# Layer-1 attention: later chunks projected inside a pair, the row of block 0 behind a pair's tiles, twelve parts of projections kept for the row's two items

**Profile.** The page is one execution under the profiler, slowest core; times in us unless marked ns, Lnnn a source line. Parts: engine busy times, 40 slices in busy tenths (PEclk is TensorE's granted clock), DMA queues, the critical chain, the costliest instruction groups (busy, mean ns, idle before and its releaser), DMA issues. The chain is left out here.

```text
span 1791.9 us, 32649 instructions; the slowest of 8 cores (1782.3 to 1791.9 us)
## 1 busy us (share of the span) xinstructions
PE 1661.3 (93%) x10787; PEld 777.5 (43%) x10940; DVE 1178.0 (66%) x2095; ACT 881.7 (49%) x1949; POOL 119.1 (7%) x221
## 2 busy tenths in 40 slices
PE   5899999889999999999999899887989999899999
PEld 2344444334444444444454444433434443454444
DVE  3677766564555655556688888887867888872542
ACT  2556666641110001112228788787858878751321
POOL 1000000000000001100001111101510000000000
PEclk9899999999999999999999999997999999999999
DMA  9400000219777669983007788984144232333241
GB/s 203 106 1 1 2 1 1 37 39 233 220 199 230 208 202 241 250 246 73 1 8 107 108 116 118 128 121 75 32 136 135 71 83 74 103 130 119 94 141 48
DMA packets 190546, 198.95 MB, mean 111 GB/s; under 512 B 125104, under 2 KB 165168, under 8 KB 180016
## 3 DMA queue, kind: packets, MB, share of 16 engines
q1 hardware_dynamic: 174080, 164.21, 33.5%
q0 software_dynamic: 16304, 32.64, 12.7%
HBM read 166.53 MB, written 33.55 MB: 112 GB/s over the span
## 5 line engine op out<-in xcount | busy, mean ns | idle before, releaser
L843 PE MATMUL banks<-lnT,wgu 128*128 128x512 bf16 x1474 | 327.0, 382 | 7.5 <-DVE f0hT L956 3.9
L1747 PE MATMUL banks<-q1T,t 128*128 128x512 bf16 (+1 forms) x1066 | 220.1, 361 | 12.6 <-DVE g1a L1902 9.4
L843 PEld LDWEIGHTS banks<-lnT,wgu 128*128 128x128 bf16 x1504 | 147.8, 98 | 185.5 <-issue 11.1
L907 ACT ACTIVATE f0si<-banks 128x1024 bf16<-128x1024 f32 x48 | 49.2, 1024 | 363.1 <-PE banks L843 347.5
L1773 PE MATMUL banks<-g1t,q1T 128*128 128x512 fp8e4 x896 | 193.6, 379 | 0.0
L1747 PEld LDWEIGHTS banks<-q1T,t 128*128 128x128 fp8e4 x1088 | 97.5, 97 | 134.5 <-issue 25.3
L1773 PEld LDWEIGHTS banks<-g1t,q1T 128*128 128x128 bf16 x896 | 87.7, 98 | 105.7
L1275 PE MATMUL banks<-lnT,wqk 128*128 128x512 bf16 x463 | 126.5, 382 | 5.0 <-issue 2.2
L956 DVE TENSOR_TENSOR f0hT<-f0si,banks 128x1024 bf16<-128x1024 bf16 x48 | 58.5, 1220 | 106.2 <-PE banks L843 101.5
L1426 ACT ACTIVATE a1pp<-banks,a1nm 128x192 bf16<-128x192 f32 x248 | 103.3, 429 | 43.6 <-DVE a1nm L1517 26.6
L533 ACT ACTIVATE a0bq<-banks,a0qb 128x1024 bf16<-128x1024 f32 (+3 forms) x128 | 97.0, 790 | 53.0 <-PE banks L428 52.5
(11 more groups left out here) (240 smaller groups left out, 2841.3 us busy)
## 6 DMA issues: line engine op xcount, KB each, us to landing
f0wst<-g1w_d SPq DMA_DIRECT2D x64, 1024.0 KB, 6.0
q1T<-hs_scr SPq DMA_DIRECT2D x7, 2048.0 KB, 9.9
hs_scr<-g1hsp SPq DMA_DIRECT2D x26, 512.0 KB, 3.3
wgu<-f0wgu_d POOLq DMA_DIRECT2D x24, 512.0 KB, 7.8
xs<-x SPq DMA_DIRECT2D x8, 1024.0 KB, 11.7
t_scr<-f0wt SPq DMA_DIRECT2D x32, 256.0 KB, 4.0
xo<-xs SPq DMA_DIRECT2D x16, 512.0 KB, 8.8
g1t<-t_scr SPq DMA_DIRECT2D x1, 4096.0 KB, 24.2
```

What stands on the lines that cost most here:

```text
L843: mm = t.matmul(R[:, k % 4, 512 * n2:512 * (n2 + 1)], wgu[:, cc % 3, x, j, :], lnT[:, j, t0 + 512 * n2:t0 + 512 * (n2 + 1)], start=(j == 0 ...
L1747: mm = t.matmul(hc[:, n % 2, a:b], t1[:, (c + 16) % NC, j, :], q1T[:, j, a:b], start=(j == 0), stop=(j == ND - 1))
```

**Starting point.**

| what | before |
|---|---|
| time, median of 3 runs | 1795.17 us (1791.59 to 1796.01) |
| profiled execution, its own time | 1793.59 us |
| span of its slowest core (core 0) | 1791.9 us |
| spans of the eight cores | 1782.3 to 1791.9 us |
| granted TensorE clock, mean per core | 0.983 to 0.988 |
| TensorE busy, share of the span | 1661.3 us, 93% |
| VectorE busy | 1178.0 us, 66% |
| ScalarE busy | 881.7 us, 49% |
| GpSimd busy | 119.1 us, 7% |

**Task.**

```python
x = x + _L0_attn_ref(_layernorm(x), ...)
x = x + _L0_ffn_ref(_layernorm(x), ...)
x = x + _L1_attn_ref(_layernorm(x), Wq, bq, Wk, bk, Wv, bv, Wo, bo, global_indices=[0, 31])
x = x + _L1_ffn_ref(_layernorm(x), ...)

def _L1_attn_ref(x, ...):
    q, k, v = proj(Wq, bq), proj(Wk, bk), proj(Wv, bv)          # (b, h, n, dh)
    row_scores = einsum('bhgqd,bhkd->bhgqk', gq, k) * scale      # the global blocks' queries, all keys
    out_rows = einsum('bhgqk,bhkd->bhgqd', softmax(row_scores), v)
    kw, vw = [previous, own, next block] of k, v
    out_local = softmax(qb @ kw * scale) @ vw
    out_gk = softmax(qb @ keys of the global blocks * scale) @ their values
    final = out_local + out_gk
    final[global blocks] = out_rows
    return final @ Wo.T + bo
```

**Change tried.** The prologue keeps eight projections of the first pair (q0, k0, v0, k3, v7, v1, v2, k1). The others (q1, k2, q2, q3, v3 to v6) are laid inside the pair that uses them, so that every pair from 0 to 6 holds twelve projections and pair 7 four. The row's two items stand behind the sixteen tiles of a pair, and in pair 7 between tile 7 and tile 8; of a pair's 48 parts of projections twelve are kept for the row's two items, three at each of their four places. In pair 7 `finish` begins at the eighth item, pauses for the items 14 and 15 counted from 0 (i = last + 14 and last + 15), and goes on. Fourteen of the sixteen additions of `bo` are done in the last phase of layer 0, behind the norm of their tile; two stay in the prologue. Waits, buffers of the row and the loads of weights follow the new order.

```diff
--- before.py
+++ after.py
@@ -704,6 +704,9 @@
             + [("tern", 1, i) for i in range(F0_W)])
 
 
+F0_BIAS = {5: (0, 1, 2), 6: (3, 4), 7: (5, 6), 8: (7,), 9: (8,), 10: (9,), 11: (10,), 12: (11,), 13: (12,), 15: (13,)}
+
+
 def f0_order():
 
 
@@ -972,6 +975,10 @@
                                 v.tensor_scalar(cs[:, x, :], cw[:, :, x], tsc[:, 0, 0:1], None, ALU.mult)
                     elif it[0] == "Y":
                         norm_dve_apply(v, N, xs, lsc, it[1], it[1])
+                        for ti in F0_BIAS.get(it[1], ()):
+                            if ti == 0:
+                                v.wait_ge(l_c, 64)
+                            v.tensor_tensor(xs[:, ti, :], xs[:, ti, :], bo[:, :], ALU.add)
                     elif it[0] == "D":
                         _, ph, ti = it
                         d = dno[it]
@@ -995,6 +1002,7 @@
 A1_RING = 4
 A1_ITEMS = 18
 A1_OWN = 7
+A1_TILES = [tuple(range(18))] * 7 + [tuple(range(8)) + (16, 17) + tuple(range(8, 16))]
 A1_AHEAD = (("P", "q", 0, 0), ("P", "k", 0, 0), ("P", "v", 0, 0))
 
 
@@ -1013,25 +1021,47 @@
         out.append(("N", k))
         if k >= 1:
             out.append(("Z", k - 1))
-    for c in range(4):
-        out += [("P", "q", 0, c, 0, ND), ("B", 4 * c), ("P", "k", 0, c, 0, ND), ("B", 4 * c + 1),
-                ("P", "v", 0, 2 * c, 0, ND), ("B", 4 * c + 2), ("P", "v", 0, 2 * c + 1, 0, ND), ("B", 4 * c + 3)]
-    items = [(p, m) for p in range(8) for m in (16, 17) + tuple(range(NT))]
+    out += [("P",) + x + (0, ND) for x in (("q", 0, 0), ("k", 0, 0), ("v", 0, 0), ("k", 0, 3), ("v", 0, 7),
+                                           ("v", 0, 1), ("v", 0, 2), ("k", 0, 1))]
+    out[3:3] = [("B", 14)]
+    out[5:5] = [("B", 15)]
+    items = [(p, m) for p in range(8) for m in A1_TILES[p]]
     fill, n = [], 0
+
+    def pieces(p):
+        own = [("q", p, 1), ("k", p, 2), ("q", p, 2)]
+        if p % 2 == 0 and p < 7:
+            own += [("v", p // 2, 3), ("q", p, 3), ("v", p // 2, 4), ("v", p // 2, 5), ("v", p // 2, 6)]
+        else:
+            own += [("q", p, 3)]
+        if p in (1, 3, 5):
+            own += [("v", (p + 1) // 2, c) for c in (0, 7, 1, 2)]
+        if p < 7:
+            own += [("q", p + 1, 0), ("k", p + 1, 0), ("k", p + 1, 3), ("k", p + 1, 1)]
+        return own
 
     def part(due):
         while n - len(fill) < due:
             out.append(fill.pop(0))
+
+    def due(p, h):
+        if p == 7:
+            return min(n, h * n // 12)
+        return h * (n - 12) // 32 if h < 32 else n - 12 + 3 * (h - 32)
+
+    def row_values(pr):
+        while fill and fill[0][4] > 0:
+            out.append(fill.pop(0))
+        out.extend([("A", pr, 0), ("A", pr, 1)])
+    row_at = {p: (A1_ITEMS * (p + 1), A1_ITEMS * (p + 1) + 2) for p in range(6)}
+    last = 7 * A1_ITEMS
+    row_at[6], row_at[7] = (last, last + 1), (last + 10, last + 11)
     for i in range(len(items) + A1_LAG):
         if i < len(items):
             p, m = items[i]
-            if m == 16:
-                fill = []
-                for c in range(4 if p < 7 else 0):
-                    todo = [("P", "q", p + 1, c), ("P", "k", p + 1, c)]
-                    if p < 6:
-                        todo.append(("P", "v", p // 2 + 1, 4 * (p % 2) + c))
-                    fill += [x + (j, j + 2) for x in todo for j in range(0, ND, 2)]
+            x = i % A1_ITEMS
+            if x == 0:
+                fill = [("P",) + y + (j, j + 2) for y in pieces(p) for j in range(0, ND, 2)]
                 n = len(fill)
             out.append(("S", p, m))
         if 0 <= i - 1 < len(items) and items[i - 1][1] < 16:
@@ -1039,32 +1069,36 @@
         if i < len(items):
             if m < 16:
                 out.append(("G", p, m))
-            if p < 7:
-                part(min(n, (2 * (i % A1_ITEMS) + 1) * n // 33))
+            part(due(p, 2 * x + 1))
         if 0 <= i - 1 < len(items):
             pr, mr = items[i - 1]
-            if mr == 17:
+            if mr < 16:
+                out += [("X", pr, mr), ("T", pr, mr)]
+        for pr in range(8):
+            f, rx = row_at[pr]
+            every = 2 if pr < 6 else 1
+            if i == f:
                 out.append(("F", pr))
-            elif mr < 16:
-                out += [("X", pr, mr), ("T", pr, mr)]
-            if mr == 0:
+            if i == rx:
                 out.append(("RX", pr))
-            if mr in (1, 3, 5, 7):
-                out.append(("RT", pr, (mr - 1) // 2))
+            if i > rx and (i - rx) % every == 0 and (i - rx) // every <= 4:
+                out.append(("RT", pr, (i - rx) // every - 1))
         if i < len(items):
             out.append(("E", p, m))
         if i >= A1_LAG:
             pr, mr = items[i - A1_LAG]
             if mr < 16:
                 out.append(("V", pr, mr))
-            if mr == 7:
-                while fill and fill[0][4] > 0:
-                    out.append(fill.pop(0))
-                out += [("A", pr, 0), ("A", pr, 1)]
-        if i < len(items) and p < 7:
-            part(min(n, (2 * (i % A1_ITEMS) + 2) * n // 33))
-        elif i >= 7 * A1_ITEMS + A1_LAG + 4:
-            finish(i - 7 * A1_ITEMS - A1_LAG - 4)
+            if mr == 10 and 0 < pr < 7:
+                row_values(pr - 1)
+        if i in (last + 9, last + 18):
+            row_values(6 if i == last + 9 else 7)
+        if i < len(items):
+            part(due(p, 2 * x + 2))
+        if last + 7 <= i < last + 14:
+            finish(i - last - 7)
+        elif i >= last + 16:
+            finish(i - last - 9)
     finish(NT - 2)
     finish(NT - 1)
     return out + [("H", 0, 512), ("M", 15), ("C", 15), ("Q", 14), ("H", 0, 1024), ("H", 1, 512), ("Z", 15),
@@ -1098,12 +1132,10 @@
     by = ["n" if it[0] == "Q" else "q" if it[:2] == ("P", "q") else "p" for it in users]
     freed = [(x, by[:n + 1].count(x)) for n, x in enumerate(by)]
     n_pre = 16
-    last_qk = [banked[("P", "k", pr, 3)] for pr in range(8)]
-    first_v = banked[("P", "v", 0, 7)]
     n_proj = sum(it[0] == "P" for it in users)
 
     def item(pr, m):
-        return A1_ITEMS * pr + (m + 2) % A1_ITEMS
+        return A1_ITEMS * pr + A1_TILES[pr].index(m)
 
     def scores_free(e, pr, m, x):
         if item(pr, m) >= 2:
@@ -1123,9 +1155,9 @@
         pp = place(nc, p + "pp", 128, [128, A1_RING, 2, 384], BF16)
         pt = place(nc, p + "pt", 134, [128, A1_RING, 768], BF16)
         gv = sb("gv", [128, 512], BF16)
-        row = [place(nc, p + f"row{i}", kb, [128, T], BF16) for i, kb in enumerate((104, 108, 32))]
-        rowT = [place(nc, p + f"rowT{i}", kb, [128, T], BF16) for i, kb in enumerate((108, 68, 36))]
-        row, rowT = [row[0]] * 6 + row[1:], [rowT[0]] * 6 + rowT[1:]
+        row = [place(nc, p + f"row{i}", kb, [128, T], BF16) for i, kb in enumerate((104, 108, 68, 32))]
+        rowT = [place(nc, p + f"rowT{i}", kb, [128, T], BF16) for i, kb in enumerate((108, 64, 36))]
+        row, rowT = [row[0]] * 5 + row[1:], [rowT[0]] * 5 + [rowT[1]] * 2 + rowT[2:]
         lx = [place(nc, p + f"lx{i}", kb, [128, D], F32) for i, kb in enumerate((120, 112, 40))]
         q1c = place(nc, p + "q1c", 44, [128, 2, D], BF16)
         half = sb("half", [128, NT, 2], F32)
@@ -1179,12 +1211,11 @@
                 g.drain().then_inc(cst, 1)
 
                 def projections(pr):
-                    g.wait_ge(s_pj, signalled[("P", "k", pr - 2, 3)] + 1)
+                    g.wait_ge(s_pj, signalled[("P", "q", pr - 2, 3)] + 1)
                     if pr in (3, 5):
-                        g.wait_ge(s_pj, signalled[("P", "v", (pr - 1) // 2 - 1, 7)] + 1)
+                        g.wait_ge(s_pj, signalled[("P", "v", (pr - 1) // 2 - 1, 6)] + 1)
                     for q in range(8):
-                        if 16 * (pr - 2) + q > 3:
-                            g.wait_ge(s_av, 16 * (pr - 2) + q - 3)
+                        g.wait_ge(s_av, 16 * (pr - 2) + q + 6)
                         x, j = q // 4, 2 * (q % 4)
                         g.dma_start(wqk[:, pr % 2, x, j:j + 2, :], wqk_d[pr, :, x, j:j + 2, :]
                                     ).then_inc(w_qk[pr % 2], 16)
@@ -1194,6 +1225,7 @@
                                         ).then_inc(w_v[a % 2], 16)
 
                 def output_weights(j0, av):
+                    g.wait_ge(s_ar, 8)
                     for j in range(j0, j0 + 4):
                         g.wait_ge(s_av, av + 2 * (j - j0))
                         g.dma_start(wo[:, j:j + 1, :], wo_d[:, j:j + 1, :]).then_inc(w_o, 16)
@@ -1279,6 +1311,9 @@
                             mm.then_inc(s_pj, 1)
                     elif it[0] == "S" and it[2] < 16:
                         _, pr, m = it
+                        for x in {0: (("k", 0), ("k", 3), ("q", 0)), 3: (("k", 1),), 4: (("q", 1),),
+                                  7: (("k", 2),), 8: (("q", 2),), 12: (("q", 3),)}.get(m, ()):
+                            pj_out(t, banked[("P", x[0], pr, x[1])])
```

(13 more changed lines are left out.)

**Effect.** Slower: a run takes 1.1% more time than it did.

The changed kernel took 1815.45 us (median of 4 runs) against 1794.9 us for the kernel before (4 runs); the ratio of the two is 1.0114, with a 95% interval of 1.009 to 1.0137. It is slower by some 20 us where 11 us less were forecast. In some runs the cores of one die or of both show a lower clock and the time is longer (one of these four: 1982.67 us, at 0.85 to 0.86), and all ratios and intervals leave such runs out.

A forecast was written before the change was run, and what follows sets the result against it. TensorE was taken to set the prologue's pace, VectorE close behind, with TensorE having room in the late pairs. Terms -14 + 1 + 3 + 1 - 2 = -11 us gave 1784 us, range 1775 to 1792.

The forecast's parts named there:

- The prologue: Stretch before the pairs: eight projections moved out save 8 x 1.74 = 14 us; bunched bias additions in layer 0 cost 1 us.
- Pairs 0 to 5: Pairs keeping twelve projections each: the row's gain of some tenths a pair is eaten by new waits, so zero change.
- the strongest way to the other side: Eight pairs each lose 2.2 us to waits on same-pair chunks and a later row: 17.6 us, 1802 us; slower by over 0.3%: 0.07.
- Pair 6: Four more projections, 7 us of TensorE against some 3 to 4 us of room: +3 us.
- Pair 7 ahead of the output projections: Four projections in pair 7's first seven items, where TensorE is half idle: +1 us.
- TensorE would hold its clock: TensorE kept busy in pair 7 should hold the clock, where the first fifteen output matmuls took 5.57 us: -2 us.
- The output projections: The row's two items move into this stretch, about +2 us, given back by the output projections' earlier start.

**Why the prediction was wrong.**

The change moved eight projections out of the prologue of layer 1's attention into the pairs of heads that use them, put the scores of the first block's queries (the row, two items of work) behind a pair's sixteen tiles (one item each), kept twelve of a pair's 48 parts of projections for the row's two items, and let pair 7's output projections begin two items earlier, with a pause of two items. It was forecast to save 11 us; it cost 20 (ratio 1.0114, 1.009 to 1.0137).

**The main cause** is the uneven spread of the projections. With the parts spread evenly over a pair, and nothing else altered, the ratio fell from 1.0114 to 1.0038 (1.0021 to 1.0055), so the spread cost about 14 of the 20 us. Three parts at each of the four places of the row's items fill TensorE there (5.84 of 6 us busy) while ScalarE works 3.11 and VectorE 4.43 us: the two items take 6.4 us instead of 3.5. The sixteen tiles, from which those parts were taken, get hardly shorter (on the mean of eight cores 37.8 us, with the even spread 38.1), since TensorE waits there for the other two engines. The largest such wait comes behind tile 2 of every pair from 1 to 6, where VectorE renormalises the row for 1.8 us, ScalarE waits 1.66 and TensorE 1.53 us. Behind it TensorE mostly ran at 0.5 of its clock for 3.4 to 6.8 us, and on the slowest core the mean clock in the pairs fell from 0.99 to 0.93. With the renormalisation left out the clock was 0.99 again and the ratio 1.0041, though the row's items stayed at 6.4 us. The clock itself is a small part of the cost: a core whose clock stood at 0.98 in the pairs (before 0.99) lost 23.8 us in them all the same. The same spread alone in the kernel before cost 9 us (1.0051, 1.0034 to 1.0067) at a clock of 0.98.

The forecast missed by some 32 us on the mean of eight cores (11 less forecast, 21.3 more measured): 17.8 in pairs 0 to 5, 1.8 in pair 6 and 13 in pair 7 with the output projections.

**The prologue: right.** Eight projections at 1.74 us less 1 us for the additions of the bias in layer 0 were to give 13 us; the first exponential came 13.0 us earlier on the mean of eight cores (17.8 on the slowest, 4.7 to 18.8 on the others). VectorE's additions found their room in layer 0: in the stretch from 840 to 880 us it works 33.7 us instead of 25.3, and TensorE stays full.

**Pairs 0 to 5: the step that failed.** They were put at zero, with twelve projections each before and after. They grew by 23.7 us on the slowest core and by 17.8 on the mean of eight. The forecast counted projections and not where in the pair they fall, although the number twelve for the row's items stood in the change: 12 parts are 24 matmuls of 512 columns, 5.2 us at the 0.2175 us a matmul that 1.74 / 8 gives, in a place that had taken 3.7 us in all with five parts in it. That the pairs might lose was named as the strongest way to the other side, at 2.2 us a pair, but by waits of the tiles on chunks projected in the same pair and on the later row. The first kind did not come: TensorE's waits for the evacuation of a chunk fell from 6.0 to 0.2 us in the pairs, on the mean of eight cores. Of the second kind is the wait of 1.5 us behind tile 2. A slip of reading did no harm: the 285 us given for seven pairs end at the row's second exponential of pair 7, so that they hold one item too many, and the seven take 282.7 us.

**Pair 6: right in kind, mis-sized.** Four more projections were put at 3 us; it grew by 5.8 with the uneven spread (4.8 on the mean of eight cores). With the even one it took 40.7 to 42.1 us in three profiles instead of 38.2, close to those 3.

**Pair 7 ahead of the output projections: right in the main.** The row's two items left this part and took 3.7 us with them, four projections came in for a forecast 1 us, and it took 15.2 instead of 17.3 us. That TensorE would hold its clock, for 2 us less, came only in part: the clock stayed full in this part up to its last us, where before 20.5 us at the lower one began in it (at 1217.8 us), but it fell as the output projections began. The fifteen matmuls of the first output tile took 4.73 us instead of 5.57, and 5.72 once more behind the pause.

**The output projections: the second miss.** The row's two items in this stage were to be given back by the earlier start; the stage grew from 78.6 to 91.5 us (to 93.0 on the mean of eight cores). Begun two items later and without the pause, on top of the even spread, it took 81.8 us and the kernel 8 us less (0.9992, 0.9969 to 1.0015, instead of 1.0038). Behind the pause TensorE waits 2.82 and 1.40 us and then does its matmuls at half pace. A further 3.4 us wait was made by ScalarE's first exponential of row 7, which stood behind the product of row 6; with that product one item sooner the two output tiles moved from 8.3 to 5.8 us apart and the stage lost 4 us on the mean of eight cores, but the kernel's time (1.0094, 1.0065 to 1.0123) does not show it apart from the change.

**What stays open.** With the parts spread evenly and the output projections begun two items later and without a pause, the kernel is no faster than before, although the prologue's gain is there. On the mean of eight cores its first exponential comes 13.6 us earlier; pairs 0 to 5 take 4.3 us more than before, pair 6 takes 2.4, pair 7 with the output tiles 6.5 more. Pair 6 holds four projections more. Of the last 6.5, about 5 (an estimate, against the usual 5.2 us between two tiles) are one stretch of 10 us between the third output tile and the fourth, in which TensorE waits 4.3 us for VectorE; no run took it out. In the pairs, the row's renormalisation still takes a step of 4.2 us from one tile's exponential to the next, before 3.0, which would be the first suspect; that was argued from the steps, and no run isolates it.

**What to carry to other kernels.**

Work that moves from a stage of its own into the gaps of another is free only where the gaps are: count it against the busy engine of each item, not of the whole stage. Filler for TensorE belongs beside the items in which the other engines are slow; packed beside the ones in which they have little to do it added its full time there (2.6 us of matmuls, 2.8 us a pair), and the rest gained almost nothing. Before a stretch is emptied of TensorE's work, look for the chain of small operations in it that this work had covered, and read the clock behind it. And before the slowest core's stages are explained one by one, look at the mean of all: here the slowest core's prologue gain was 17.8 us where the mean was 13.0.

**What the runs showed of the hardware.**

A hole of 1.5 us in TensorE's work, in a stretch in which it was busy 2.13 of 4 us, was followed by a stretch at 1.2 GHz (granted clock 0.57 in the next 4 us), although TensorE then had no gap. The clock fell so behind 36 of 48 such holes (six pairs, eight cores), for 3.4 to 6.8 us, and behind none of the 48 places where, with VectorE's renormalisation left out, the wait was 0.35 us. With the hole gone the mean clock of the stage went from 0.93 to 0.99 on the slowest core.

Four operations of VectorE on one or two columns and two on 1024, one behind another, took 1.8 us (1053.68 to 1055.48), of which the two large ones took 0.88. The Trainium skill says in "VectorE: DVE Perf Modes", section "The DRAIN you can't avoid", that the pipeline is emptied behind every operation and that leaving out the signals between them does not help; the starts here lie 0.22 to 0.31 us apart for operations listed at 0.15 to 0.23 us, with an explicit wait between them, and no run here tried them without.
